# Layer 0 of a two-layer state-space and mixture model: the order of its front products, dt in fp32, and the normalised input in a buffer of its own

## The chip, the core and the metric

## The reference

Eight sequences of 512 tokens, 256 channels, fp32, go through two layers; each has a mixer and a feed-forward part with experts, with a residual and a layer normalisation behind each. The change lies in layer 0 alone. Its mixer, cut to what matters:

```python
xn = (x - mu) * rsqrt(var + LN_EPS) * ln_w + ln_b
zxbcdt = xn @ in_proj_w.T                  # z 512, xBC 640, dt 8 columns
xBC = silu(conv1d_causal(xBC, conv_w, 4 taps) + conv_b)
xs, Bm, Cm = xBC[..., :512], xBC[..., 512:576], xBC[..., 576:]
dt = softplus(dt + dt_bias)                # 8 heads
A = -exp(A_log)
# state-space scan per head: decays exp(segment sums of dt * A), pair products Cm . Bm
y = ssd(xs * dt, dt * A, Bm, Cm) + D_skip * xs
yg = y * silu(z)
yg = yg * rsqrt(mean(yg**2) + RMS_EPS) * norm_w
out = x + yg @ out_proj_w.T
# behind it: x1 = layernorm(x + out), then top-2 of 8 low-rank experts on x1, residual, layernorm
```

## The kernel before

`layer0` handles a sequence as four tiles of 128 tokens, in three stages: `front_stage` (normalise, project, convolve, dt, decays), `ssd_stage` (four chunks of the scan, gating, output projection) and `experts_stage`. Each engine has its own copy of the three. `in_turn` runs them step by step through `STEPS` ("start", 0a, 0b, ... 3b, 4a to 4d), and in each step first the scan of one sequence, then the front of the next, then the experts of the one before. So every engine has an order written by hand, and the engines meet by semaphores: `Count` counts events of a sequence, and `Banks` hands PSUM banks from use to use in a fixed list (`open` waits until the bank's previous use is drained, `read` until it is filled, `taken` until it is drained). The loop body holds two sequences.

The front of a sequence. VectorE takes the moments of four tiles ("start", L699 to L706), GpSimd raises variance to the power −0.5 (L449), and VectorE normalises into `xhat` in step 0b, with four instructions of one helper (L710). `xhat` shares its buffer with `u`, the residual sum of the sequence before, so the normalise waits until `x1` has been made from `u` (step 0a, also L710). TensorE turns `xhat` (`norm_in`, step 1a, L969), ScalarE scales it to `xn_t` and splits a rounded part `xn_hi` off, VectorE the rest `xn_lo`. In step 1b `dt_in` makes dt for four tiles with three products for each half of the channels, 24 in all, with 8 columns each, through the helper `split_product` (L933), and then the first conv block with six products of 512 columns; the same line makes the gates z. VectorE reads dt at L752, the taps are at L742, ScalarE's first tap at L577. Then come four more conv blocks (steps 2a to 3b), the row sums of dt * A (L1008), and in step 4a the sums for the decays (`decays_in`, L1000), in 4b the pair products of B and C (`pairs_in`, L1018), in 4c `first_chunk`: the transposes of B, the first chunk's inputs (L952), its segment sums (L945, L946) and its gate.

The banks: `front` has two, and its uses alternate. The list ends conv blocks, "decays", "cb". So the decays take the bank of the last but one conv block and the pair products ("cb") that of the last one, which VectorE's last taps release.

ScalarE in the tail: in 4a `decays_out` (silu of the last block L583, exponential of the decays L607, copy of the pair products L610), in 4b the copy of yg (L624) and its square (L628), which TensorE's output product of the last chunk (L1046) and GpSimd wait for. VectorE then adds the residual (L815), takes the moments of u, and `first_multiply` (L715) makes the first mix of the next scan. The moments of the experts' result v (L699) and its normalise x2 (L710, written to `xres`) stand ahead of it, behind the experts' residual (L904); `wd`, the decays times dt, is L801. The expert stage's turning of x1 is L1095 (steps 0b and 1a), its gate product L1105.

GpSimd's operations per chunk are `inputs` (L457, L462, L464) and `gated` (L506), and the kept state (L489).

Of the kernel before, what the change touches and what calls it, by code (L numbers as in the profile page):

```python
# [11 lines left out]
ALU = mybir.AluOpType  # L12
# [45 lines left out]
L0_COLS, L0_SPLIT_COLS, L1_COLS = 29824, 13600, 43200  # L58
# [153 lines left out]
def first(s, n):  # L212

    return isinstance(s.index, int) and s.index == n

def layer0(nc, keep, ctx, dram, arena, split, consts, xres):
# [28 lines left out]
    w_b = cut.take(D)  # L246
    spare = cut.take(1)
# [14 lines left out]
    u = xhat = cut.take(TILES, D)  # L262
# [37 lines left out]
    x1 = cut.take(2, TILES, D)  # L300
# [25 lines left out]
    front = banks("front", bank[0:2], [f"xn{k}" for k in range(KD)] + ["dt"] + [f"conv{m}" for m in conv_order] + ["decays", "cb"])  # L326
# [42 lines left out]
    LOADS = 10  # L369
# [22 lines left out]
    def _(sp):  # L392
# [10 lines left out]
        sp.dma_start(w_b, dram["w_b"]).then_inc(ready, 16)  # L403
        sp.dma_start(d_skip, dram["d_skip"].partition_broadcast(P)).then_inc(ready, 16)
# [130 lines left out]
    def _(act):  # L535
# [22 lines left out]
        def front_stage(s):  # L558
# [43 lines left out]

            def decays_out():
                silu(4)

# [3 lines left out]
                ps = front.read(act, s, "cb")  # L609
                front.drain(nc.scalar.copy(gm.rearrange("p j l -> p (j l)"), ps[:]), "cb")  # L610

            def first_chunk():
# [6 lines left out]
                    "3a": run_out, "3b": lambda: silus(2, 4, 4), "4a": decays_out, "4c": first_chunk}  # L619
# [56 lines left out]
    def _(dve):  # L676
# [41 lines left out]
        def front_stage(s):  # L718
# [84 lines left out]
            def first_multiply():  # L803
# [4 lines left out]
            return {"start": norm, "0b": normed, "1a": split, "1b": dt_in, "2a": lambda: other_taps(1), "2b": dt_out, "3a": run_rest,  # L808
                    "3b": lambda: other_taps(4), "4a": state_weights, "4c": first_multiply}
# [51 lines left out]
        def experts_stage(s):  # L861
# [11 lines left out]
            def normed():  # L873
                dve.wait_ge(rstd1_ready.sem, rstd1_ready.upto(s))
                normalise(lambda j: x1[:, s.par, j], lambda j: u[:, j], mv1, rstd1).then_inc(x1_ready.sem, 1)
# [26 lines left out]
            def residual(n):  # L902
                ps = exp.read(dve, s, f"ffn{n}")
                ins = nc.vector.tensor_tensor(v[:, 2 * n:2 * n + 2], ps[:].rearrange("p (j d) -> p j d", d=D),  # L904
                                              x1[:, s.par, 2 * n:2 * n + 2], ALU.add)
# [17 lines left out]
    def _(pe):  # L923
# [24 lines left out]

        def xs_in(s, j):
# [12 lines left out]
        def front_stage(s):  # L962
            def norm_in():
                for k in range(KD):
                    ps = front.open(pe, s, f"xn{k}")
                    if k == 0:
                        pe.wait_ge(xhat_ready.sem, xhat_ready.upto(s))
# [6 lines left out]

            def conv_in(n):
                m = conv_order[n]
                ps = front.open(pe, s, f"conv{m}")
                c = slice(INNER + m * P, INNER + (m + 1) * P)
                ins = split_product(ps[:], [(w_hi[:, k, c], w_lo[:, k, c]) for k in range(KD)],
# [1218 lines left out]
```

## Time and profile before

| | |
|---|---|
| median of 3 runs | 1239.4 us (1239.17 to 1240.91) |
| profiled execution | 1238.62 us, span 1236.8 us |
| TensorE products, loads | 1009.9 us (82%), 788.6 us (64%) |
| VectorE, ScalarE, GpSimd | 817.2 us (66%), 546.4 us (44%), 521.9 us (42%) |
| mean granted clock | 0.888 |

Busy times are averages over stages with different limits. Layer 0 takes the first 630 us, layer 1's mixer the next 300, its experts the last 300. In the profile a line of a helper stands for all who call it, so places are told apart by the tiles, shapes and times. An fp32 product shows as two records.

### The profile page before, as it was taken

The numbers are of one execution on the slowest core, as the hardware profiler recorded it, in microseconds if no ns is written. First come the engines' busy times: TensorE is split into PE (matmuls) and PEld (weight loads), VectorE is DVE, ScalarE is ACT, GpSimd is POOL, SyncE is SP. The second block draws the span as 40 slices with busy tenths as digits, with TensorE's granted clock in tenths as the row PEclk, the third lists the DMA queues.
The fourth block names the chain that finished last, engine by engine and source line by source line (L and its number), as shares of the span: only waits on it lengthen the run. The fifth ranks groups of instructions, "written<-read, shape, count | busy, mean of one in ns | idle before, by whom it ended". The sixth has DMA issues, their size and how long they took to land. (4 is left out here: it accounts for less than half of the span.)

```text
span 1236.8 us, 17717 instructions
## 1 busy us (share of the span) xinstructions
PE 1009.9 (82%) x5184; PEld 788.6 (64%) x5185; DVE 817.2 (66%) x1852; ACT 546.4 (44%) x775; POOL 521.9 (42%) x490
## 2 busy tenths in 40 slices
PE   2788897989889797989627788887637999999996
PEld 2556675767667575766513344444536889999996
DVE  3556687775868778586448999999842445554554
ACT  2444445354444535445126556554214344444441
POOL 2142626243262635337125767888730222222222
PEclk9778998997889899899758889888667999999998
DMA  6100000000000000000061000000025611111110
GB/s 231 23 1 14 1 14 1 5 11 0 14 0 14 1 5 10 0 14 1 0 214 64 1 1 18 17 17 17 31 73 195 223 48 34 34 34 41 33 34 5
DMA packets 31012, 46.16 MB, mean 37 GB/s; under 512 B 4653, under 2 KB 24750, under 8 KB 30704
## 3 DMA queue, kind: packets, MB, share of 16 engines
q1 hardware_dynamic: 21360, 31.47, 8.7%
q10 hardware_dynamic: 6192, 5.68, 1.9%
q0 software_dynamic: 3408, 8.43, 1.9%
q8 instruction: 19, 0.31, 0.1%
q14 instruction: 33, 0.27, 0.1%
HBM read 34.38 MB, written 11.05 MB: 37 GB/s over the span
## 5 line engine op out<-in xcount | busy, mean ns | idle before, releaser
L933 PE MATMUL l_bank<-l_split 128*128 128x512 f32 (+1 forms) x624 | 151.5, 387 | 10.3 <-DVE l_split L789 7.0
L2057 PE MATMUL moe_hidden<-l_buffers,xres 128*128 128x128 f32 x1248 | 148.6, 278 | 0.6 <-ACT xres L1988 0.6
L2057 PEld LDWEIGHTS moe_hidden<-l_buffers,xres 128*128 128x128 f32 x1248 | 145.2, 195 | 1.0 <-ACT xres L1988 1.0
L2066 PE MATMUL moe_out<-l_buffers 128*128 x624 | 141.0, 379 | 0.0
L933 PEld LDWEIGHTS l_bank<-l_split 128*128 128x128 f32 x624 | 112.0, 208 | 39.4 <-issue 15.4
L2066 PEld LDWEIGHTS moe_out<-l_buffers 128*128 128x128 f32 x624 | 115.6, 190 | 14.2
L1756 PE MATMUL l_bank<-l_buffers 128*128 128x512 f32 x192 | 102.7, 686 | 23.0 <-DVE l_buffers L1570 11.5
L742 DVE SCALAR_TENSOR_TENSOR l_buffers<-l_bank,l_buffers 128x511 f32<-128x511 f32 (+2 forms) x120 | 89.0, 748 | 37.0 <-ACT l_buffers L577 34.2
L1994 ACT ACTIVATE l_buffers<-l_buffers 128x1024 f32<-128x1024 f32 x39 | 41.2, 1057 | 159.2 <-DVE l_buffers L2012 159.2
L1958 POOL TENSOR_TENSOR l_buffers<-l_buffers 128x1 f32<-128x1 f32 x39 | 22.2, 570 | 186.8 <-DVE l_buffers L2028 186.8
L1046 PE MATMUL l_bank<-l_buffers 128*128 128x256 f32 x256 | 76.8, 452 | 18.4 <-ACT l_buffers L624 14.1
L506 POOL TENSOR_TENSOR l_buffers<-l_buffers 128x512 f32<-128x512 f32 x32 | 60.7, 1897 | 66.4 <-DVE l_buffers L832 66.0
L1756 PEld LDWEIGHTS l_bank<-l_buffers 128*128 128x128 f32 x192 | 41.6, 225 | 72.8 <-issue 53.5
L1046 PEld LDWEIGHTS l_bank<-l_buffers 128*128 128x128 f32 x256 | 55.3, 227 | 43.8 <-ACT l_buffers L624 13.2
L1988 ACT COPY xres<-l_buffers 128x2048 f32 x39 | 73.8, 1892 | 18.6 <-issue 18.0
L457 POOL TENSOR_TENSOR l_buffers<-l_buffers 128x512 f32<-128x512 f32 x32 | 34.2, 1069 | 111.1 <-ACT l_buffers L552 111.1
L1068 PEld LDWEIGHTS l_bank<-l_buffers 128*128 128x128 f32 x512 | 64.5, 204 | 25.5 <-issue 21.2
L2012 DVE TENSOR_TENSOR l_buffers<-moe_hidden,l_buffers 128x1024 f32<-128x1024 f32 x39 | 47.7, 1224 | 44.2 <-PE moe_hidden L2057 44.2
L1068 PE MATMUL l_bank<-l_buffers 128*128 128x64 f32 x512 | 68.8, 291 | 1.9 <-DVE l_buffers L715 1.5
L556 ACT ACTIVATE l_buffers<-l_bank 128x512 f32<-128x512 f32 x32 | 19.2, 599 | 109.1 <-PE l_bank L933 109.0
L577 ACT ACTIVATE l_buffers<-l_bank,l_buffers 128x512 f32<-128x512 f32 x40 | 31.1, 776 | 74.6 <-PE l_bank L933 74.6
L2020 DVE TENSOR_TENSOR l_buffers<-moe_out,l_buffers 128x256 f32<-128x256 f32 x39 | 16.6, 425 | 67.6 <-PE moe_out L2066 67.6
(263 smaller groups left out, 2192.2 us busy)
## 6 DMA issues: line engine op xcount, KB each, us to landing
l_buffers<-in_w SPq DMA_DIRECT2D x16, 1024.0 KB, 6.2
l_buffers<-slots ACTq DMA_DIRECT2D x39, 129.0 KB, 2.2
xres<-in_x SPq DMA_DIRECT2D x1, 3584.0 KB, 17.0
l_buffers<-in_w_in SPq DMA_DIRECT2D x1, 1160.0 KB, 8.1
l_buffers<-in_tables SPq DMA_DIRECT2D x1, 1032.0 KB, 6.5
l_buffers<-l_buffers SPq DMA_DIRECT2D x8, 128.0 KB, 2.2
l_split<-l_own_hi SPq DMA_DIRECT2D x8, 128.0 KB
l_split<-l_own_lo SPq DMA_DIRECT2D x8, 128.0 KB
```

What stands on the lines that cost most here:

```text
L457: nc.gpsimd.tensor_tensor(x_dt[:, j % 2].rearrange("p (h d) -> p h d", h=HEADS), x, spread(dt[:, s.par, j], 2, HEADDIM), ALU.mult).then_in ...
L506: nc.gpsimd.tensor_tensor(yg[:, j % 2], y[:, j % 2], z[:, j % 2], ALU.mult).then_inc(yg_ready.sem, 1)
L742: ins = nc.vector.scalar_tensor_tensor(out=a[:, back:], in0=ps[:, 0:SEQ - back], scalar=conv_w[:, m, TAPS - 1 - back:TAPS - back], in1=a[: ...
L933: ins = mm(ps, a, b, start=(i == 0), stop=(i + 1 == len(pairs)))
L1046: ins = mm(ps[:, 0:D], yg_t[:, j % 2, k], w_out[:, k], start=(k == 0), stop=(k == INNER // P - 1))
L1068: ins = mm(ps[:, c], mix[:, j % 2, h], x_dt[:, j % 2, c], start=True, stop=True)
L1756: ins = mm(ps[:], w_in[:, k, m * P:(m + 1) * P], xc[:, s.par, k], start=(k == 0), stop=(k == KD - 1))
L1988: nc.scalar.copy(w1_now[:, s.par], weights[:, bass.ds(e * EXPERT_COLS, KD * FF)]).then_inc(w1_ready.sem, 1)
L1994: nc.scalar.activation(h_t[:, s.par], h_t[:, s.par], ACT.Gelu_apprx_tanh).then_inc(gelu_ready.sem, 1)
L2012: nc.vector.tensor_tensor(h_t[:, s.par], hidden_t[s.par][:].rearrange("p (f t) -> p f t", f=FFB), spread(b1[:, bass.ds(e * FFB, FFB)], 2, ...
L2057: ins = mm(hidden_t[s.par][:, f * P:(f + 1) * P], w1_now[:, s.par, k * FF + f * P:k * FF + (f + 1) * P], x_t[:, s.par, k], start=(k == 0), ...
L2066: ins = mm(outs[s.par][:, 0:D], h_t[:, s.par, f], weights[:, bass.ds(e * EXPERT_COLS + (KD * FF + f * D), D)], start=(f == 0), stop=(f == ...
```

## The change

- A buffer `xhat` of its own (`u` keeps the other). The normalise of the input moves on VectorE from step 0b to 0a, ahead of x1's, and no longer waits for x1. `x1` has one buffer instead of two.
- dt comes from eight fp32 products of `xn_t` and `w_dt`, a new fp32 load of the dt columns of the input projection (the number of awaited loads goes from 10 to 11). Between the tiles stand the products of the first conv block, two behind each tile from the second on; the wait for the split input is behind the first tile.
- The order of the front's bank uses ends "cb", "decays". TensorE makes pair products and the transposes of B in 4a, the decays in 4b; ScalarE makes silu and the copy of the pair products in 4a, the decays' exponential in 4b, behind yg's copy and square; VectorE makes `wd` in 4b.
- `keep_running`: four products of 512 columns into a bank that the next product overwrites, ahead of three waits: in `norm_in` (not in the first sequence), in `pairs_in`, and in the output product of the last chunk.

```diff
@@
-L0_COLS, L0_SPLIT_COLS, L1_COLS = 29824, 13600, 43200
+L0_COLS, L0_SPLIT_COLS, L1_COLS = 29840, 13600, 43200
...
+    w_dt = cut.take(KD, HEADS)
...
-    u = xhat = cut.take(TILES, D)
+    u, xhat = cut.take(TILES, D), cut.take(TILES, D)
...
-    x1 = cut.take(2, TILES, D)
+    x1 = cut.take(TILES, D)
...
-    front = banks("front", bank[0:2], [f"xn{k}" for k in range(KD)] + ["dt"] + [f"conv{m}" for m in conv_order] + ["decays", "cb"])
+    front = banks("front", bank[0:2], [f"xn{k}" for k in range(KD)] + ["dt"] + [f"conv{m}" for m in conv_order] + ["cb", "decays"])
...
-    LOADS = 10
+    LOADS = 11
@@ SyncE
         sp.dma_start(w_b, dram["w_b"]).then_inc(ready, 16)
+        sp.dma_start(w_dt, dram["w_in"].rearrange("(k p) n -> p k n", p=P)[:, :, INNER + CONV:]).then_inc(ready, 16)
         sp.dma_start(d_skip, dram["d_skip"].partition_broadcast(P)).then_inc(ready, 16)
@@ ScalarE
+            def last_silu():
+                silu(4)
+                ps = front.read(act, s, "cb")
+                front.drain(nc.scalar.copy(gm.rearrange("p j l -> p (j l)"), ps[:]), "cb")
+
             def decays_out():
-                silu(4)
-
                 ps = front.read(act, s, "decays")
...
-                ps = front.read(act, s, "cb")
-                front.drain(nc.scalar.copy(gm.rearrange("p j l -> p (j l)"), ps[:]), "cb")
...
-                    "3a": run_out, "3b": lambda: silus(2, 4, 4), "4a": decays_out, "4c": first_chunk}
+                    "3a": run_out, "3b": lambda: silus(2, 4, 4), "4a": last_silu, "4b": decays_out, "4c": first_chunk}
@@ VectorE
             def normed():
-                if not (first(s, 0) or first(s, 1)):
-
-                    dve.wait_ge(x1_ready.sem, x1_ready.upto(s, -1))
                 dve.wait_ge(rstd_ready.sem, rstd_ready.upto(s))
...
-            return {"start": norm, "0b": normed, "1a": split, "1b": dt_in, "2a": lambda: other_taps(1), "2b": dt_out, "3a": run_rest,
-                    "3b": lambda: other_taps(4), "4a": state_weights, "4c": first_multiply}
+            return {"start": norm, "0a": normed, "1a": split, "1b": dt_in, "2a": lambda: other_taps(1), "2b": dt_out, "3a": run_rest,
+                    "3b": lambda: other_taps(4), "4b": state_weights, "4c": first_multiply}
@@ TensorE
+        def keep_running(ps):
+
+            for i in range(4):
+                mm(ps[:], ident_r, spread(below, 1, 4), start=True, stop=True)
...
                     if k == 0:
+                        if not first(s, 0):
+                            keep_running(ps)
                         pe.wait_ge(xhat_ready.sem, xhat_ready.upto(s))
...
             def dt_in():
-                pe.wait_ge(xn_split.sem, xn_split.upto(s))
+                for k in range(KD):
+                    front.taken(pe, s, f"xn{k}")
                 ps = front.open(pe, s, "dt")
-                c = slice(INNER + CONV, PROJ)
+                conv = front.open(pe, s, f"conv{conv_order[0]}")
+                pairs = conv_pairs(conv_order[0])
                 for j in range(TILES):
-                    t = slice(j * P, (j + 1) * P)
-                    ins = split_product(ps[:, j * HEADS:(j + 1) * HEADS],
-                                        [(xn_hi[:, s.par, k, t], xn_lo[:, s.par, k, t]) for k in range(KD)],
-                                        [(w_hi[:, k, c], w_lo[:, k, c]) for k in range(KD)])
-                front.fill(ins, "dt")
-                conv_in(0)
+                    for k in range(KD):
+                        ins = mm(ps[:, j * HEADS:(j + 1) * HEADS], xn_t[:, k, j * P:(j + 1) * P], w_dt[:, k],
+                                 start=(k == 0), stop=(k == KD - 1))
+                    if j + 1 == TILES:
+                        front.fill(ins, "dt")
+                    if j == 0:
+                        pe.wait_ge(xn_split.sem, xn_split.upto(s))
+                    else:
+                        for i in range(2 * j - 2, 2 * j):
+                            ins = mm(conv[:], *pairs[i], start=(i == 0), stop=(i + 1 == len(pairs)))
+                front.fill(ins, f"conv{conv_order[0]}")
...
                 ps = front.open(pe, s, "cb")
+                keep_running(ps)
                 pe.wait_ge(c_moved[s.par], s.half * 16 + 16)
...
-            def first_chunk():
                 ps = ssd.open(pe, s, "b_tok")
...
                 ssd.fill(ins, "b_tok")
+
+            def first_chunk():
...
-                    "3b": lambda: conv_in(4), "4a": decays_in, "4b": pairs_in, "4c": first_chunk}
+                    "3b": lambda: conv_in(4), "4a": pairs_in, "4b": decays_in, "4c": first_chunk}
...
                 ps = ssd.open(pe, s, f"out{j}")
+                if j == TILES - 1:
+                    keep_running(ps)
                 ssd.taken(pe, s, f"yg{j}")
```

## Rows read from the trace of the kernel before

**Rows 1.** Stretches, two whole sequences: us, busy time per engine, PEclk granted clock, DMA

```profile
281.00:354.60 73.60, 66.09 (x320) 52.16 (x320) 53.62 (x122) 33.60 (x53) 31.08 (x31) 0.84 0.04 6
...
426.70:495.00 68.30, 58.44 (x320) 46.21 (x320) 52.27 (x122) 33.38 (x53) 30.94 (x30) 0.95 0.04 6
```

**Rows 2.** Waits of TensorE, second to last front: us in total, times, longest

```profile
PE l_bank L969 <- DVE l_buffers L710: 23.0, 7, 4.6
```

**Rows 3.** Timeline, VectorE from 270.9 us: start us, us, instruction, idle and its end

```profile
270.86 1.41 DVE L699 BATCH_NORM_STATS2 l_buffers<-xres 128x6 f32 x4 [1.30 <-issue]
...
272.83 1.38 DVE L710 TENSOR_SCALAR l_buffers<-l_buffers 128x256 f32<-128x256 f32 x4
...
276.46 4.50 DVE L710 TENSOR_SCALAR l_buffers<-xres,l_buffers 128x256 f32 x4
```

**Rows 4.** Timeline, GpSimd, same stretch

```profile
272.96 1.29 POOL L449 TENSOR_TENSOR l_buffers<-l_buffers 128x4 f32<-128x4 f32 x1 [1.52 <-DVE l_buffers L706]
...
277.40 1.09 POOL L464 TENSOR_TENSOR l_buffers<-l_buffers 128x512 f32<-128x512 f32 x1
```

**Rows 5.** Timeline, TensorE, same stretch

```profile
274.98 0.60 PE L1095 MATMUL l_bank<-consts,l_buffers 128*128 128x128 f32 x4
...
281.02 1.67 PE L969 MATMUL l_bank<-consts,l_buffers 128*128 128x128 f32 x8 [4.08 <-DVE l_buffers L710]
```

**Rows 6.** Timeline, TensorE: dt behind one gate product, and the experts' gates

```profile
226.35 1.84 PE L1105 MATMUL l_bank<-l_buffers 128*128 128x8 f32 x16
...
291.51 2.96 PE L933 MATMUL l_bank<-l_split 128*128 128x512 f32 x25
```

**Rows 7.** Stretches at half clock behind dt and in the tail

```profile
295.00:305.30 10.30, 10.30 (x38) 8.94 (x36) 6.27 (x17) 3.96 (x6) 2.05 (x2) 0.50 0.00 0
332.60:339.40 6.80, 5.67 (x17) 4.79 (x18) 5.02 (x20) 2.16 (x7) 2.04 (x4) 0.50 0.00 0
```

**Rows 8.** Timeline, VectorE: reading of dt, taps of the second block

```profile
225.05 0.19 DVE L752 TENSOR_TENSOR l_buffers<-l_bank,l_buffers 128x32 f32<-128x32 f32 x1 [3.48 <-PE l_bank L933]
...
233.44 2.31 DVE L742 SCALAR_TENSOR_TENSOR l_buffers<-l_bank,l_buffers 128x511 f32<-128x511 f32 x3
...
305.94 0.75 DVE L742 SCALAR_TENSOR_TENSOR l_buffers<-l_bank,l_buffers 128x511 f32<-128x511 f32 x1 [1.62 <-ACT l_buffers L577]
```

**Rows 9.** Timeline, VectorE: tails of two sequences

```profile
257.89 0.68 DVE L904 TENSOR_TENSOR l_buffers<-l_bank,l_buffers 128x512 f32<-128x512 f32 x1
...
268.35 1.21 DVE L715 TENSOR_TENSOR l_buffers<-l_buffers 128x1024 f32<-128x1024 f32 x1
...
330.40 0.68 DVE L904 TENSOR_TENSOR l_buffers<-l_bank,l_buffers 128x512 f32<-128x512 f32 x1
...
332.85 1.40 DVE L699 BATCH_NORM_STATS2 l_buffers<-l_buffers 128x6 f32<-128x256 f32 x4
...
336.40 1.39 DVE L710 TENSOR_SCALAR xres<-l_buffers 128x256 f32 x4 [1.52 <-POOL l_buffers L449]
...
341.46 1.64 DVE L715 TENSOR_TENSOR l_buffers<-l_buffers 128x1024 f32<-128x1024 f32 x1 [0.41 <-ACT l_buffers L546]
```

**Rows 10.** Timeline, ScalarE in the tail

```profile
331.16 1.28 ACT L607 ACT_TABLE_LOAD   x1
...
333.07 0.60 ACT L624 COPY l_buffers<-l_bank 128x512 f32<-128x512 f32 x1
```

**Rows 11.** Timeline, TensorE in the tail

```profile
327.95 0.75 PE L1000 MATMUL l_bank<-l_buffers,consts 128*128 128x32 f32 x6
...
330.61 1.15 PE L1018 MATMUL l_bank<-l_buffers 64*128 64x128 f32 x8 [1.43 <-DVE l_buffers L742]
333.73 3.78 PE L1046 MATMUL l_bank<-l_buffers 128*128 128x256 f32 x8 [1.97 <-ACT l_buffers L624]
...
340.13 1.56 PE L933 MATMUL l_bank<-l_split 128*128 128x512 f32 x6
```

**Rows 12.** Timeline, SyncE at the start

```profile
4.26 1.70 SPq L402 DMA_DIRECT2D l_buffers<-in_w_g  x1
```

More of the change, by code:

```diff
@@ L874, in normed @@
                 dve.wait_ge(rstd1_ready.sem, rstd1_ready.upto(s))
-                normalise(lambda j: x1[:, s.par, j], lambda j: u[:, j], mv1, rstd1).then_inc(x1_ready.sem, 1)
+                normalise(lambda j: x1[:, j], lambda j: u[:, j], mv1, rstd1).then_inc(x1_ready.sem, 1)
             def best_two():
@@ L904, in residual @@
                 ins = nc.vector.tensor_tensor(v[:, 2 * n:2 * n + 2], ps[:].rearrange("p (j d) -> p j d", d=D),
-                                              x1[:, s.par, 2 * n:2 * n + 2], ALU.add)
+                                              x1[:, 2 * n:2 * n + 2], ALU.add)
                 exp.drain(ins, f"ffn{n}")
@@ L973, in norm_in, with conv_pairs @@
                     pe.wait_ge(w_split, 4)
+            def conv_pairs(m):
+                c = slice(INNER + m * P, INNER + (m + 1) * P)
+                return [(a, b) for k in range(KD)
+                        for a, b in ((w_hi[:, k, c], xn_hi[:, s.par, k]), (w_hi[:, k, c], xn_lo[:, s.par, k]),
+                                     (w_lo[:, k, c], xn_hi[:, s.par, k]))]
             def conv_in(n):
@@ L977, in conv_in @@
                 ps = front.open(pe, s, f"conv{m}")
-                c = slice(INNER + m * P, INNER + (m + 1) * P)
-                ins = split_product(ps[:], [(w_hi[:, k, c], w_lo[:, k, c]) for k in range(KD)],
-                                    [(xn_hi[:, s.par, k], xn_lo[:, s.par, k]) for k in range(KD)])
+                pairs = conv_pairs(m)
+                for i, (a, b) in enumerate(pairs):
+                    ins = mm(ps[:], a, b, start=(i == 0), stop=(i + 1 == len(pairs)))
                 front.fill(ins, f"conv{m}")
             def dt_in():
-                pe.wait_ge(xn_split.sem, xn_split.upto(s))
+                for k in range(KD):
+                    front.taken(pe, s, f"xn{k}")
                 ps = front.open(pe, s, "dt")
-                c = slice(INNER + CONV, PROJ)
+                conv = front.open(pe, s, f"conv{conv_order[0]}")
+                pairs = conv_pairs(conv_order[0])
                 for j in range(TILES):
-                    t = slice(j * P, (j + 1) * P)
-                    ins = split_product(ps[:, j * HEADS:(j + 1) * HEADS],
-                                        [(xn_hi[:, s.par, k, t], xn_lo[:, s.par, k, t]) for k in range(KD)],
-                                        [(w_hi[:, k, c], w_lo[:, k, c]) for k in range(KD)])
-                front.fill(ins, "dt")
-                conv_in(0)
+                    for k in range(KD):
[9 more added lines that the diff above has]
+                front.fill(ins, f"conv{conv_order[0]}")
             def decays_in():
@@ L1095, in x1_in @@
                         ins = nc.tensor.transpose(ps[:, (j * KD + k) * P:(j * KD + k + 1) * P],
[L1096 removed]
+                                                  x1[:, 2 * n + j, k * P:(k + 1) * P], ident)
                 exp.fill(ins, f"x1_{n}")
```

1 line of the change is left out of this document (removed).

## The prediction

> **What bounds the kernel now.** I read the views in this order: length and clock of whole sequences by stretch, TensorE's longest waits, then the timelines around each place that the diff touches, with the granted clock there. Layer 0 fills the first half of the span. From the second sequence on, one takes about 70 us from `norm_in` to the next `norm_in`, with TensorE busy most of the time and VectorE, next, for some 53 us [rows 1]. TensorE's mean clock is 0.84 in one sequence and 0.95 in another, and the first is 5.3 us longer. The clock has two levels, full and half; so 0.84 over 73.6 us is 23.6 us at half and some 11.8 us of lost work, and 0.95 over 68.3 us is 6.8 us at half and 3.4 lost.
>
> The largest wait of TensorE is that of the turning of the normalised input, L969, behind VectorE's normalise, L710: 23.0 us in seven sequences [rows 2]. VectorE takes the moments of the next input, normalises x1, handles chunk 0, and only then normalises the input, in 4.50 us for four instructions, where the same four for x1 took 1.38 [rows 3]. GpSimd works through `inputs` and `gated` beside the slow four [rows 4]. TensorE starts at 281.02, after 4.08 us without work [rows 5].
>
> Two more places matter. The 24 small `dt` products take, with one gate product, 2.96 us [rows 6] and end at 294.47; right behind them the clock is at half for 10.3 us [rows 7]. From there to the taps of the second conv block it is 11.4 us, but 8.4 in the sequence before (225.05 to 233.44 [rows 8]). And in the tail, the last taps end where L904 starts, at 330.40 [rows 9]. ScalarE then loads a table for the decays ahead of the copy of yg [rows 10]; TensorE waits 1.43 and 1.97 us, starts the last output product at 333.73 and needs 3.78 us for it [rows 11], at half clock [rows 7].
>
> I cut a sequence into five legs: `norm_in` to the end of dt; dt to the second block's taps; those to the end of the last taps, a chain of VectorE that the diff does not touch; the last taps to M, the end of the next sequence's first `multiply`; and M to the next `norm_in`.
>
> **The change, leg by leg.** *dt.* Out go 24 products of 8 columns: 2.96 less one wide product of 0.26 (six take 1.56 [rows 11]), 2.7 us. In come eight fp32 products, in the trace 16 records like the 16 of the gates, which take 1.84 us at full clock [rows 6]: 0.9 us less. Four of the first conv block's products now stand between them, so dt is complete after 1.84 + 1.0, as late as before, but that block 0.5 us behind it instead of 1.5. Its taps and all of VectorE behind them come about 0.9 us earlier: 8.4 becomes 7.5. Where the clock falls it was 11.4. The wide products leave no 2.7 us of small products alone, but the gates' 1.84 still follow. I take 7.7, nearer to the fast row, against the mean of 9.9: 2.2 us saved (bounds 0.9, with the clock as before, and 3.9). That the fp32 input is ready before its split parts hides nothing, as TensorE comes to dt some 10 us after `norm_in`.
>
> *Tail.* The decays, not the pair products, now need the bank that the last taps release. From the decays' start to the output product TensorE worked 333.73 − 327.95 − 1.43 − 1.97 = 2.4 us [rows 11]; add 0.6 for the moved transposes of B (four, as the turning) and twice about 1.0 for four overwritten products, and the output product starts at 333.0 without a wait, and at full clock takes half of 3.78: done by 334.9, not 337.5. ScalarE's silu ends at 331.16, the pairs' and yg's copies take 0.60 each [rows 10], so yg is there at 332.4, before TensorE asks; the second burst costs 0.6 there, under cover of what follows. Next late is VectorE. The table load, 1.28, and the decays' exponential come behind yg's square, which I put at 0.9: 334.9, and `wd` at 335.1. The moments of v can start at 331.1 and x2 3.55 us behind them, as before (332.85 to 336.40 [rows 9]): 334.7, so `wd` is late by 0.4. Then x2 1.39, residual about 0.5, moments 2.0 [rows 3], multiply 1.21: M at 340.2, 9.8 us behind the taps. Before it was 12.7 here and 11.7 in the sequence before [rows 9]. Against the mean of 12.2: 2.4 us. Bounds: 3.2, if `wd` hides, and −0.7 if all this runs at half clock (each burst 2.0, output 3.78, M some 12.3 behind the taps).
>
> *M to `norm_in`.* The normalise of the input now waits for GpSimd's inverse deviation, which is there at 274.25, 3.4 us behind the start of the moments at 270.86 [rows 3, 4]. GpSimd goes straight on with three multiplications of chunk 1. Beside such operations, of 1.09 each [rows 4], four normalise instructions took 4.50; with three of them, three instructions wait and the fourth does not: 3 × 1.09 + 0.35 = 3.6. x1 follows in 1.4 and is ready 8.4 us behind the moments' start, at 279.3; y of chunk 0, its state and multiply are queued behind that on VectorE. But TensorE needs x1 for L1095 at 274.98, ahead of `norm_in` [rows 5]: **the wait does not go, it moves to x1.** After it come the work that was done ahead of the old wait, 281.02 − 4.08 − 274.98 = 2.0, and four overwritten products, 1.0, then `norm_in`, with its input long there: 282.3 against 281.02, 1.2 us lost. The own buffer frees nothing more, since the old wait was on VectorE's own earlier instruction. The next in line, `gated` on GpSimd for y of chunk 0, has to reach TensorE only behind `norm_in` and a second L1095, over 3 us later. Bounds: 0, if the first instructions come before GpSimd's, and 5.2 lost in the rival below.
>
> The Trainium skill (SBUF — State Buffer, Terms) says that VectorE and GpSimd hold the port pair that they share exclusively, for a whole instruction. Strictly taken each of the three would wait for a whole operation and then run for 0.35 of its own, and `norm_in` would come another 1 us later; the rows show 4.50 for four beside operations of 1.09, and I keep the row.
>
> *First leg.* From `norm_in` to the end of dt it is 13.5 us here [rows 5, 6], and nothing in it is touched but what stands in front. I leave it, with 1 us lost to 2 gained.
>
> *Once.* w_dt's load stands on SyncE's queue ahead of d_skip, own_first and the rest of x, and the start waits for the first two. w_g's, of the same shape of small pieces, held SyncE for 1.70 us [rows 12]. Between 0, as earlier loads are still moving, and 1.7; I take 0.9. The single x1 buffer costs nothing: its next write is a sequence away. No other transfer and no GpSimd step is moved.
>
> **Sum.** dt 7 × 2.2, and 0.9 for the first sequence, of which I have no row at full clock; tail 7 × 2.4, and 1.0 for the first, which has no output product; `norm_in` 7 × −1.2; start −0.9: 16.3 + 17.8 − 8.4 − 0.9 = 24.8 us. The profiled execution took 1238.6 us (span 1236.8) and becomes 1213.8; the median of the runs is 0.8 above it, so I forecast **1214 us**.
>
> **Rivals.** *The clock holds throughout.* For it speaks that each half-clock stretch stands behind a wait or small products, and that the change puts wide products there; against it, that x1's wait has none. It returns the mean loss, (11.8 + 3.4)/2 = 7.6 us a sequence, of which the sum has about 2.5, and of which I leave 1.7 to stretches where VectorE ends last anyway: 24.8 + 7 × 3.4 = 48.6, 1191 us. The Trainium skill (TensorE: Matmul & The Clock Gate, Why this matters for your kernels) advises leaving no idle gaps between bursts of products so that throughput does not drop inside a kernel; by that rule the result would be nearer to this rival.
>
> *The clock does not hold.* Then the overwritten products do not do what they are for: dt 0.9, tail −0.2 (middle of −0.7 and 0.3), `norm_in` −1.2 to −2.0 with products at half clock. That is −0.9 a sequence, 7 times, with 1.0 for start and first sequence gained: 1245 us; with half of the tail's gain kept, 1236.
>
> *x1 becomes the bound (slower).* Place: step 0a, where x1's normalise is now behind the input's. If both run beside GpSimd, 3.4 + 4.5 + 4.5 = 12.4, and `norm_in` is 15.4 behind the moments instead of 10.2: 5.2 us more. TensorE, idle for some 8 us, then restarts at half clock for a stretch like that behind dt, 10.3 us: 5.1 us. Less the gains of 4.6 it is 5.7 × 7 = 40 us, of which I keep two thirds, as the clock falls behind this wait at present too: 1266 us. It decides once x1 comes over 3.4 us later than I have it. Against it: GpSimd has only three operations ready, as `gated` waits for y, which VectorE issues behind x1.
>
> **Chances.** Forecast (1196 to 1230) 0.68; clock holds 0.12; clock does not hold 0.11, about a third of it each way; x1 the bound 0.09. A measurement of this kernel can tell about 0.2%, 2.5 us, from no change. Faster 0.68 + 0.12 + 0.04 = 0.84; same 0.04; slower 0.12. The range takes in the first rival and much of the second: 1189 to 1238.
>
> **What would show it.** Right: L969 follows the new products without a wait and L1095 waits for L710 instead, 3 to 5 us; the last output product no longer waits and takes about 2 us; taps to M in 9 to 10.5 us; dt to second taps in 7.5 to 8.5. Wrong: half clock behind dt or the last taps in most sequences; L1095 waiting 7 us or more; or no wait there, the input's normalise taking 0.35 us an instruction.

## The result, and the profile after

The changed kernel takes 1192.67 us (median of four runs, 1189.59 to 1193.87) against 1239.98 of the kernel before (four runs): a ratio of 0.9614, 95% interval 0.9594 to 0.9635. It is 47 us faster, where 25 were forecast. The 1192.67 lie outside the 1196 to 1230 that had the chance of 0.68, and inside the full range, 1189 to 1238, only because that took in the rival in which the clock holds. The profiled execution took 1192.23 us, with a span of 1190.4 and a mean granted clock of 0.924 (0.888 before).

The page of the changed kernel, busy times and the line of the granted clock:

```profile
PE 981.7 (82%) x5212; PEld 766.8 (64%) x5213; DVE 803.9 (68%) x1852; ACT 545.1 (46%) x775; POOL 525.8 (44%) x490
...
PEclk9899999989999999998578988887759999999999
```

TensorE is busy for 28 us less. A slice of the clock's line is 29.8 us; of the first eighteen, all in layer 0, only two are below 9. The same shows in whole sequences. Stretches of the changed kernel, columns as in [rows 1]: two sequences, then what stands behind dt, the tail, and the rest of a wait ahead of `norm_in`:

```profile
257.90:322.60 64.70, 57.56 (x325) 45.06 (x324) 51.00 (x122) 32.24 (x53) 28.58 (x28) 1.00 0.04 7
322.60:390.80 68.20, 59.63 (x325) 46.92 (x324) 51.61 (x122) 34.65 (x55) 32.55 (x32) 0.95 0.04 7
270.00:281.00 11.00, 11.00 (x72) 8.63 (x70) 9.31 (x28) 7.04 (x11) 2.79 (x4) 1.00 0.00 0
301.70:311.80 10.10, 8.48 (x48) 6.68 (x46) 8.55 (x30) 6.34 (x12) 6.24 (x8) 1.00 0.00 0
250.60:257.40 6.80, 4.33 (x15) 3.78 (x16) 4.64 (x9) 2.86 (x4) 4.28 (x4) 0.51 0.00 0
```

Both stretches that were at 0.50 [rows 7] have a clock of 1.00. What is left at half clock in these two sequences is one stretch of 6.8 us, at 383.8, at the new place of the wait; the last line above, from 250.6, shows the same place two sequences earlier.

The five legs of the prediction, worked out from the starts of `norm_in`, of dt's reading, of the taps and of the first `multiply` in the timelines, as means of the second to the seventh sequence, in us:

| leg | before | after | change | forecast |
|---|---|---|---|---|
| 1 `norm_in` to dt | 13.74 | 12.11 | −1.63 | 0 |
| 2 dt to second taps | 9.67 | 7.07 | −2.60 | −2.2 |
| 3 to the end of the last taps | 24.06 | 24.06 | 0 | 0 |
| 4 last taps to M | 11.96 | 9.49 | −2.47 | −2.4 |
| 5 M to next `norm_in` | 11.02 | 12.08 | +1.06 | +1.2 |
| sequence | 70.45 | 64.81 | −5.64 | −3.4 |
| of it at half clock | 15.5 | 2.8 | −12.7 | |

Over all eight sequences that is 15.3 us less in leg 1, 18.0 in leg 2, 0.2 in leg 3, 16.6 in leg 4, 2.4 more in leg 5, a start 0.9 later and 1.2 less behind the last M: 48.0 us of layer 0. Its end can be read from one row in each trace, the first turning of layer 1; in the changed kernel

```profile
590.04 1.94 PE L1769 MATMUL l_bank<-consts,l_buffers 128*128 128x128 f32 x8 [14.79 <-ACT l_buffers L1432]
```

and in the kernel before

```profile
638.07 1.94 PE L1745 MATMUL l_bank<-consts,l_buffers 128*128 128x128 f32 x8 [14.79 <-ACT l_buffers L1408]
```

So 48.0 us came out of layer 0, and layer 1, whose code is the same, took 1.6 us longer (598.7 to 600.4 up to the end of the span).

Now the places. In the changed kernel the helpers' lines are L713 (normalise), L702 (moments), L718 (multiply); `norm_in` is L976, x1's turning L1119, the bursts L952, dt L1004 and its conv products L1012, the output product L1070. The longest wait of TensorE:

```profile
PE l_bank L1119 <- DVE l_buffers L713: 23.7, 7, 7.5
...
PE l_bank L933 <- DVE l_buffers L815: 5.9, 6, 1.5
```

Of the seven, 7.5 is behind the last front; the six others are 0.65 to 4.34. VectorE at the crossing of two sequences, as [rows 3]:

```profile
244.93 1.41 DVE L702 BATCH_NORM_STATS2 l_buffers<-xres 128x6 f32 x4 [1.46 <-issue]
...
248.09 3.54 DVE L713 TENSOR_SCALAR l_buffers<-xres,l_buffers 128x256 f32 x4 [1.13 <-POOL l_buffers L451]
251.55 1.37 DVE L713 TENSOR_SCALAR l_buffers<-l_buffers 128x256 f32<-128x256 f32 x4
252.84 0.68 DVE L832 TENSOR_TENSOR l_buffers<-l_bank,l_buffers 128x512 f32<-128x512 f32 x1
```

GpSimd beside it, as [rows 4]:

```profile
248.02 1.04 POOL L459 TENSOR_TENSOR l_buffers<-l_buffers 128x512 f32<-128x512 f32 x1
249.02 1.09 POOL L464 TENSOR_TENSOR l_buffers<-l_buffers 128x512 f32<-128x512 f32 x1
250.07 1.08 POOL L466 TENSOR_TENSOR l_buffers<-l_buffers 128x512 f32<-128x512 f32 x1
```

And TensorE, as [rows 5] and [rows 11]: the same crossing, dt, the tail:

```profile
253.07 1.09 PE L1119 MATMUL l_bank<-consts,l_buffers 128*128 128x128 f32 x4 [4.34 <-DVE l_buffers L713]
...
256.51 1.55 PE L952 MATMUL l_bank<-l_split 128*128 128x512 f32 x4
257.90 1.04 PE L976 MATMUL l_bank<-consts,l_buffers 128*128 128x128 f32 x8
...
266.94 0.95 PE L1004 MATMUL l_bank<-l_buffers 128*128 128x8 f32 x8
267.75 0.72 PE L1012 MATMUL l_bank<-l_split 128*128 128x512 f32 x2
...
302.87 1.17 PE L952 MATMUL l_bank<-l_split 128*128 128x512 f32 x4
303.88 1.89 PE L1070 MATMUL l_bank<-l_buffers 128*128 128x256 f32 x8
...
308.60 1.66 PE L933 MATMUL l_bank<-l_split 128*128 128x512 f32 x6 [1.46 <-DVE l_buffers L815]
...
319.70 0.66 PE L1119 MATMUL l_bank<-consts,l_buffers 128*128 128x128 f32 x4 [2.22 <-DVE l_buffers L713]
```

`norm_in` follows the burst without a wait, and x1's turning has the wait instead. The output product starts without a wait 2.2 us behind the last taps, whose end is the start of L904 at 301.69, and takes 1.89 us instead of 3.78. One small wait is new: the gate product at 308.60 needs the bank that the residual of the last output product releases. M is at 311.75, the end of this row of VectorE, 10.0 behind the taps:

```profile
301.69 0.68 DVE L904 TENSOR_TENSOR l_buffers<-l_bank,l_buffers 128x512 f32<-128x512 f32 x1
...
305.96 2.19 DVE L713 TENSOR_SCALAR xres<-l_buffers 128x256 f32 x4
...
310.52 1.23 DVE L718 TENSOR_TENSOR l_buffers<-l_buffers 128x1024 f32<-128x1024 f32 x1
```

### The profile page after: what moved, and what is told of

It reads as the page before. It is cut to its first block and busy times, and to the rows that moved or that the text cites. A ratio compares the mean times of both kernels' runs of the same rounds, so it can differ in the third digit from the quotient of the medians.

```text
span 1190.4 us, 17777 instructions
## 1 busy us (share of the span) xinstructions
PE 981.7 (82%) x5212; PEld 766.8 (64%) x5213; DVE 803.9 (68%) x1852; ACT 545.1 (46%) x775; POOL 525.8 (44%) x490
## 5 line engine op out<-in xcount | busy, mean ns | idle before, releaser
L508 POOL TENSOR_TENSOR l_buffers<-l_buffers 128x512 f32<-128x512 f32 x32 | 76.8, 2401 | 81.2 <-DVE l_buffers L832 80.9
L1780 PEld LDWEIGHTS l_bank<-l_buffers 128*128 128x128 f32 x192 | 41.1, 222 | 67.7 <-issue 53.6
L1092 PEld LDWEIGHTS l_bank<-l_buffers 128*128 128x128 f32 x512 | 59.6, 191 | 24.1 <-issue 19.3
L1070 PE MATMUL l_bank<-l_buffers 128*128 128x256 f32 x256 | 62.6, 387 | 8.8 <-DVE l_buffers L821 8.8
L1092 PE MATMUL l_bank<-l_buffers 128*128 128x64 f32 x512 | 63.8, 278 | 2.8 <-DVE l_buffers L718 2.1
L1070 PEld LDWEIGHTS l_bank<-l_buffers 128*128 128x128 f32 x256 | 46.5, 190 | 28.5 <-DVE l_buffers L821 20.2
L459 POOL TENSOR_TENSOR l_buffers<-l_buffers 128x512 f32<-128x512 f32 x32 | 33.6, 1050 | 65.8 <-ACT l_buffers L554 65.8
L2044 DVE TENSOR_TENSOR l_buffers<-moe_out,l_buffers 128x256 f32<-128x256 f32 x39 | 16.6, 425 | 67.2 <-PE moe_out L2090 67.2
L558 ACT ACTIVATE l_buffers<-l_bank 128x512 f32<-128x512 f32 x32 | 19.2, 599 | 92.3 <-PE l_bank L933 92.2
L933 PE MATMUL l_bank<-l_split 128*128 128x512 f32 x192 | 56.0, 428 | 5.9 <-DVE l_buffers L815 5.9
L451 POOL TENSOR_TENSOR l_buffers<-l_buffers 128x1 f32<-128x1 f32 (+1 forms) x56 | 48.3, 863 | 26.9 <-DVE l_buffers L709 23.9
```

Of the source, the lines that this page charges most:

```text
L451: nc.gpsimd.tensor_tensor(out, given, minus_half[:, 0:given.shape[1]], ALU.pow).then_inc(out_ready.sem, 1)
L508: nc.gpsimd.tensor_tensor(yg[:, j % 2], y[:, j % 2], z[:, j % 2], ALU.mult).then_inc(yg_ready.sem, 1)
L933: ins = mm(ps, a, b, start=(i == 0), stop=(i + 1 == len(pairs)))
L1070: ins = mm(ps[:, 0:D], yg_t[:, j % 2, k], w_out[:, k], start=(k == 0), stop=(k == INNER // P - 1))
L1092: ins = mm(ps[:, c], mix[:, j % 2, h], x_dt[:, j % 2, c], start=True, stop=True)
L1780: ins = mm(ps[:], w_in[:, k, m * P:(m + 1) * P], xc[:, s.par, k], start=(k == 0), stop=(k == KD - 1))
```

## The experiments

Three questions: which part of the change moves which leg; what holds the clock behind the wait ahead of `norm_in`; and whether that wait can go. Each kernel is the changed kernel with one edit, unless it says otherwise. The table has the ratio to the kernel before on the same chip, the start of layer 1 as above, the length of a sequence and its time at half clock (means as above), from one profiled execution each. No bursts, before with bursts, normalise back and x1 first ran on another chip than the rest.

| kernel | median us (range) | ratio, 95% | layer 1 starts | sequence | half clock |
|---|---|---|---|---|---|
| changed again | 1191.9 (1190.9 to 1193.2) | 0.962 [0.955, 0.968] | 591.3 | 65.1 | 2.8 |
| no bursts | 1194.2 (1193.3 to 1197.6) | 0.965 [0.957, 0.974] | 591.7 | 65.1 | 4.6 |
| no front burst | 1191.8 (1188.1 to 1193.9) | 0.960 [0.954, 0.966] | 588.5 | 65.0 | 5.6 |
| before, with bursts | 1230.7 (1221.7 to 1244.4) | 0.995 [0.991, 1.000] | 627.8 | 69.8 | 10.2 |
| normalise back | 1198.8 (1192.0 to 1203.9) | 0.970 [0.960, 0.979] | 586.6 | 63.7 | 2.3 |
| normalise back, no bursts | 1213.7 (1204.2 to 1219.2) | 0.977 [0.969, 0.985] | 611.0 | 67.6 | 8.0 |
| dt back | 1212.7 (1208.8 to 1214.6) | 0.979 [0.972, 0.986] | 609.7 | 67.0 | 8.0 |
| dt in one piece | 1192.6 (1186.2 to 1199.4) | 0.963 [0.957, 0.970] | 589.1 | 64.9 | 3.4 |
| tail order back | 1212.6 (1212.0 to 1213.6) | 0.979 [0.972, 0.986] | 606.8 | 66.9 | 6.3 |
| x1 first | 1182.4 (1181.1 to 1183.7) | 0.955 [0.947, 0.963] | 581.6 | 63.5 | 2.3 |
| x1 first, no front burst | 1183.2 (1179.8 to 1188.4) | 0.954 [0.948, 0.961] | 579.6 | 63.1 | 0.6 |
| x1 and first y first | 1169.2 (1166.7 to 1170.7) | 0.942 [0.936, 0.948] | 572.3 | 62.0 | 1.7 |

**The changed kernel itself again**, beside the undone parts, so that they are compared on one chip. No edit.

> The changed kernel itself, unaltered, beside the three that take parts of it back, on the same chip. 1190 to 1195 us; legs as in its first profile: 12.1, 7.5, 24.5, 9.5 to 10.0, and 10.9 to 14.5 us from M to the next input's turning.

It repeats the result, legs included. Tail order back, dt back, and normalise back without bursts ran beside it and are compared with it.

**The order of the tail undone**, with the bursts kept: banks, ScalarE, VectorE and TensorE.

```diff
-... + ["cb", "decays"])
+... + ["decays", "cb"])
-"4a": last_silu, "4b": decays_out
+"4a": decays_out                        # silu, decays, copy of the pair products
-"4b": state_weights
+"4a": state_weights
-"4a": pairs_in, "4b": decays_in
+"4a": decays_in, "4b": pairs_in         # transposes of B back in 4c
```

> The changed kernel with the tail's old order: decays ahead of the pair products on every engine, the bank list ending decays, pairs, the transposes of B behind the last output product; the bursts stay at their waits. Theory that the tail's gain is the order, since the pairs wait for the bank of the last taps and the copy of yg for the table load: last taps to M goes from 9.5 to 10.0 back to 11.3 to 12.6 us, eight times: 1205 to 1216 us. Rival, that the bursts make the tail short by keeping the clock: the leg grows by less than 1 us: 1192 to 1200 us.

It costs 20.7 us, as the theory had it; in the profiled executions 15.5 of that lie ahead of layer 1. Leg 4 goes from 9.5 to 11.25 and no other leg by more than 0.3. ScalarE and TensorE in a tail of this kernel, whose last taps end at 309.4 (L902, the line of L904 here, starts there):

```profile
312.31 0.59 ACT L625 COPY l_buffers<-l_bank 128x512 f32<-128x512 f32 x1
...
312.95 1.99 PE L1067 MATMUL l_bank<-l_buffers 128*128 128x256 f32 x8
```

The copy of yg starts 2.9 us behind the taps and the output product 3.6; in the changed kernel the product starts at 2.2. The order is what brings M forward, by 1.75 us. The clock is another matter: the product takes 1.99 us here and in three more of the seven sequences, and 2.39 to 2.48 in the other three.

**dt undone**: 24 split products, the conv block behind them.

```diff
-                    for k in range(KD):
-                        ins = mm(ps[:, j * HEADS:(j + 1) * HEADS], xn_t[:, k, j * P:(j + 1) * P], w_dt[:, k],
...
+                    ins = split_product(ps[:, j * HEADS:(j + 1) * HEADS],
...
+                conv_in(0)
```

> The changed kernel with dt from 24 split products again and the first conv block behind them, nothing between. Theory that the dt part also gives the clock: the half-clock stretch behind dt comes back in most sequences, dt to the second taps goes from 7.5 to between 8.4 and 11.6 us: 1200 to 1218 us. Rival, that the clock behind dt is held by what else the change does: 8.4 us in every sequence, 0.9 us times 7: 1197 to 1200 us.

It costs 20.8 us. Leg 2 goes from 7.07 to 9.23, from the third sequence on 8.4 to 11.6; leg 1 stays at 12.0. Two stretches behind dt in this kernel:

```profile
208.90:215.80 6.90, 6.90 (x28) 6.29 (x27) 4.39 (x12) 2.31 (x3) 0.89 (x1) 0.51 0.00 1
345.40:355.70 10.30, 10.30 (x38) 9.03 (x37) 6.11 (x16) 4.37 (x6) 2.05 (x2) 0.50 0.00 1
```

TensorE is busy for all of both, at half clock: what stands ahead of them is the small products, not a wait. They do not do it each time: in the fifth and the seventh sequence the clock is full behind them and the leg is 8.4. In the profiled executions dt undone costs 18.5 us ahead of layer 1.

**dt in fp32, in one piece**, the conv block behind it.

```diff
-                    if j == 0:
-                        pe.wait_ge(xn_split.sem, xn_split.upto(s))
-                    else:
-                        for i in range(2 * j - 2, 2 * j):
...
+                pe.wait_ge(xn_split.sem, xn_split.upto(s))
+                for i, (a, b) in enumerate(pairs):
```

> The changed kernel with the eight fp32 dt products in one piece and the first conv block's six behind them, nothing between. Theory that the wide products between the small ones keep the clock behind dt: half-clock stretches come back there in some sequences, dt to the second taps grows from 7.5 to 8.5 us or more in the mean, and the taps come later by what stands behind dt: 1198 to 1210 us. Rival, that fewer small products (16 records for 24) are enough: dt is read 1 us earlier and the conv block is complete when it is now, the leg is about 8.4 counted from the earlier reading, the sum unchanged: 1190 to 1195 us.

The same time. Leg 1 is 0.9 shorter and leg 2 0.9 longer (11.17 and 8.00), as dt is read earlier and the conv block ends when it did. So the rival holds: what helps is eight fp32 products in place of 24 split ones, whether by their number or by their type the runs don't separate. Wide ones between them do nothing that can be measured.

**The bursts**: all three left out, then the one in `norm_in` alone, then all three put into the kernel before.

```diff
-                        if not first(s, 0):
-                            keep_running(ps)
...
-                keep_running(ps)
...
-                if j == TILES - 1:
-                    keep_running(ps)
```

> The changed kernel (1192.7 us) without any of its three bursts of four overwritten products; everything else stays. Clock theory: the bursts are what holds TensorE's clock behind the moved wait and in the tail; without them half-clock stretches come back there (3 to 10 us of half clock in most sequences, the changed kernel has 0 to 7), the leg from the last taps to M grows from 9.5 to 10.0 us to 11 or 12 and the leg from the input's turning to dt from 12.1 to 13 to 16 us: 1205 to 1225 us. Order theory: the gain is from the moved products and the shorter dt alone, and a burst of about 1 us is only a cost where nothing hides it; without them the leg from M to the input's turning falls by 1.0 us in each of seven sequences: 1182 to 1187 us.

> The changed kernel without the burst ahead of the input's turning; the two in the tail stay. Theory from the runs so far, that the wide segment products behind the moved wait keep the clock and the burst stands in for them only where the move is undone: M to the input's turning falls by 0.9 us in seven sequences, the leg to dt grows by up to 0.7 as without any burst: 1188 to 1193 us. Rival, that this burst is needed: the leg to dt 13 us or more: 1196 to 1205 us.

> The kernel before (1239.4 us) with the three bursts alone, at the same three waits; order, dt and buffers as before. Clock theory: two of the bursts lie in waits that are there anyway (4 us ahead of the input's turning, 2 us ahead of the last output product), so they cost nothing and bring the clock back to full behind these waits; the stretch behind dt stays at half where it was: 1215 to 1230 us. Order theory: no gain, within 3 us of 1239.4, or up to 7 us slower.

Without them the changed kernel takes 2.3 us more than with them, and without the front one 0.1 less, both inside the intervals, though more time is at half clock. Neither theory's range holds the 1194.2: leg 5 is 0.9 shorter, leg 1 0.7 and leg 4 0.5 longer. In the kernel before they give 0.5%, with an interval that ends at no change, so the clock theory missed there too.

What they do for the clock differs by place. The last output product in the kernel without bursts, then with bursts in the kernel before:

```profile
303.06 1.99 PE L1065 MATMUL l_bank<-l_buffers 128*128 128x256 f32 x8 [0.77 <-ACT l_buffers L627]
```

```profile
330.01 1.99 PE L1056 MATMUL l_bank<-l_buffers 128*128 128x256 f32 x8
```

In the kernel before it takes 3.5 to 3.8 us. So here the new order is enough without bursts, in all seven sequences (in five of seven with the normalise back in 0b as well), and the bursts without the order in six of seven. That leg 4 is longer without them is not the clock: x2 takes 2.92 us there against 2.19, as GpSimd's `inputs` start 0.7 us earlier beside it.

Ahead of `norm_in` the burst is not enough in the kernel before:

```profile
275.64 1.97 PE L976 MATMUL l_bank<-consts,l_buffers 128*128 128x128 f32 x8 [3.65 <-DVE l_buffers L710]
```

The turning runs at half clock, and leg 1 is 17.9 us. It is 16.7 and 13.2 behind waits of 2.42 and 3.59 us in two other sequences, 11.9 behind three of 2.1, and 13.94 in the mean, against 13.74 without bursts.

**The normalise back in step 0b**, with the new buffer.

```diff
-            return {"start": norm, "0a": normed, ...
+            return {"start": norm, "0b": normed, ...
```

> The changed kernel with VectorE's normalise of the input back in step 0b, behind x1's normalise and chunk 0; it keeps its own buffer. Theory that the move only shifts the wait: x1 is no longer late, TensorE waits 3 to 4 us for the input again, behind the burst, and the leg from M to the input's turning falls by about 1 us (12.1 to 11.0) with the clock as in the changed kernel: 1185 to 1190 us. Rival, that the move is what keeps the clock, since the wide segment products now come right behind the wait instead of the turnings: the leg from the input's turning to dt grows from 12.1 to 13.5 to 16.7 us as in the kernel before: 1196 to 1215 us.

The median is 6.9 us higher, but the runs lie from 1192.0 to 1203.9, and in the profiled execution, the fastest, layer 0 is shorter than in the changed kernel. By its time the run fits the rival, by its legs the theory. Whether the move alone gains or loses stays open. What it does in the legs can be read: leg 5 is 11.24 instead of 12.08, but 13.4 instead of 9.6 in the first sequence. The wait is back ahead of `norm_in`; in this kernel

```profile
256.42 1.09 PE L976 MATMUL l_bank<-consts,l_buffers 128*128 128x128 f32 x8 [2.24 <-DVE l_buffers L713]
```

and the clock holds behind it all the way to dt:

```profile
256.40:268.30 11.90, 11.88 (x71) 9.42 (x72) 5.55 (x8) 5.95 (x10) 7.88 (x7) 1.00 0.00 0
```

**The normalise back in 0b and no bursts** (both edits above; dt and the tail are as in the changed kernel).

> The changed kernel without any burst and with the input's normalise back in step 0b, so the kernel before with the tail's order, the fp32 dt and the buffers alone. Theory that these two parts carry nearly all of the gain: 1187 to 1202 us, the legs 7.5 for dt and 9.5 to 10.7 for the tail, and the wait for the input back at its old place. Rival, that bursts or the move are needed and each stood in for the other so far: half clock behind the wait in most sequences, the leg from the input's turning to dt 13 to 17 us: 1205 to 1222 us.

The rival's range holds it. By the medians each missing alone cost 2 and 7 us, both missing cost 21.8; the runs of the three kernels (up to 1197.6, up to 1203.9, from 1204.2) don't overlap, though on two chips. `norm_in` in this kernel, and a stretch behind it:

```profile
267.01 1.09 PE L974 MATMUL l_bank<-consts,l_buffers 128*128 128x128 f32 x8 [4.09 <-DVE l_buffers L713]
```

```profile
268.20:278.50 10.30, 10.30 (x32) 6.47 (x30) 4.71 (x7) 4.85 (x9) 4.22 (x6) 0.50 0.00 0
```

Leg 1 is 14.27 here; 12.8 without the bursts alone, 11.85 without the move alone, 13.74 in the kernel before. So beside the new tail and dt either shortens leg 1, as far as one trace of each shows. Why is not isolated. The burst also takes its 1 us out of the wait: with it the waits ahead of `norm_in` are 1.25 to 2.3 us from the third sequence on, here 3.2 to 4.5. In the kernel before, whose waits with the burst reach 3.65 us, the burst alone did not shorten the leg. And without the front burst some 0.9 us of leg 1 is not the clock: the leg is 13.1 there in sequences without any half clock (x1 first, no front burst).

**x1's normalise at "start"**, ahead of the moments' result and the input's normalise, to take away the wait that the change had moved.

```diff
-            return {"0a": normed, "1b": best_two, ...
+            return {"start": normed, "1b": best_two, ...
```

> The changed kernel with VectorE's normalise of x1 moved to step start, right behind the moments of the new input and so ahead of the input's normalise. Theory that x1 is what TensorE now waits for: x1 is ready 3.4 us behind the start of the moments instead of 8.4, while GpSimd still works on the inverse deviation of the input, and the input's normalise starts as early as now; TensorE no longer waits for x1 (2.2 us in some sequences, 4.3 in others), and the input is there 7 us behind the moments, when TensorE has done turning of x1, segments and burst: 2 to 4.5 us less in each of six or seven sequences, 1170 to 1178 us. Rival, that something else is next in line at once (yg from GpSimd, the mix, or the input itself by more contention with GpSimd): 1186 to 1194 us.

All its runs lie under those of the changed kernel, by about half of what was expected; neither range holds the 1182.4. The wait at L1119 is gone, but TensorE now stops one step later, at the transposes of the third chunk; in this kernel

```profile
249.20 1.12 PE L957 MATMUL l_bank<-consts,l_buffers 128*128 128x128 f32 x4 [3.25 <-DVE l_buffers L832]
```

They need the bank that y of the first chunk releases, and that instruction stands on VectorE behind the input's normalise:

```profile
243.69 1.38 DVE L713 TENSOR_SCALAR l_buffers<-l_buffers 128x256 f32<-128x256 f32 x4
245.15 3.40 DVE L713 TENSOR_SCALAR l_buffers<-xres,l_buffers 128x256 f32 x4
248.46 0.68 DVE L832 TENSOR_TENSOR l_buffers<-l_bank,l_buffers 128x512 f32<-128x512 f32 x1
```

**The same without the front burst.**

> The kernel with x1's normalise at step start (1182.4 us) and without the burst ahead of the input's turning. There the wait stands ahead of the third chunk's inputs, L957, and the burst lies behind it. If the burst is only a cost: 0.9 us less in seven sequences, 1175 to 1179 us. If it is what keeps the clock when the wait is short: 1182 to 1190 us.

No difference: leg 5 is 1.2 shorter and leg 1 0.9 longer.

**x1's normalise at "start", and the first chunk's y ahead of the input's normalise.**

```diff
-            return {"0a": normed, "1b": best_two, ...
+            return {"start": normed, "1b": best_two, ...
...
+            def first_y():
+                y_chain.begin(s)
+                dve.wait_ge(x_d_ready.sem, x_d_ready.upto(s, 1))
+                add_y(0)                # taken out of chunk(0)
...
-            steps = {"4c": last}
+            steps = {"4c": last, "0a": first_y}
```

> The kernel with x1's normalise at step start, and with the first chunk's y also ahead of the input's normalise, as TensorE waits 1.2 to 3.3 us for the bank that y releases (L957 behind L832). Theory: y releases the bank 4 us behind the start of the moments instead of 7.7, the wait at L957 goes, the input is normalised by 8.5 us beside a GpSimd that no longer pauses, and the turning follows the burst with a wait under 1 us: 1172 to 1180 us. Rival: the input is now late by GpSimd's gated, which can run at once, and the wait returns at the input's turning: 1181 to 1190 us.

1169.2 us, 22.8 us or 1.9% under the changed kernel on the same chip; it beats both kernels, and is 3 us under the theory's range. VectorE in this kernel:

```profile
304.42 1.38 DVE L713 TENSOR_SCALAR l_buffers<-l_buffers 128x256 f32<-128x256 f32 x4
305.72 0.68 DVE L820 TENSOR_TENSOR l_buffers<-l_bank,l_buffers 128x512 f32<-128x512 f32 x1
306.32 3.94 DVE L713 TENSOR_SCALAR l_buffers<-xres,l_buffers 128x256 f32 x4
```

and TensorE, without a wait from the gate product to `norm_in`:

```profile
307.52 2.19 PE L938 MATMUL l_bank<-l_split 128*128 128x512 f32 x6
309.55 0.60 PE L1124 MATMUL l_bank<-consts,l_buffers 128*128 128x128 f32 x4
309.98 0.60 PE L962 MATMUL l_bank<-consts,l_buffers 128*128 128x128 f32 x4
...
312.27 1.04 PE L981 MATMUL l_bank<-consts,l_buffers 128*128 128x128 f32 x8
```

Leg 5 is 9.1 instead of 12.1. In two of the sequences a wait of 1.2 to 1.4 us at `norm_in` is left.

## Why the prediction was right, and which steps of it failed

- **Leg 2, dt.** Forecast 7.7 against 7.5 in the third sequence and all later ones; 18.0 us in all against 16.3. With dt undone it goes back. That conv products stand between the small ones does not matter: in one piece legs 1 and 2 have the same sum, 19.2, and the clock holds behind dt there too.
- **Leg 4, the tail.** Forecast M 9.8 behind the taps, measured 9.5 to 10.0 from the third sequence on, and 16.6 us in all against 17.8. The output product came at 2.2 instead of 2.6 and took 1.89 as forecast. In this tail x2 took 0.8 us longer than the 1.39 that I had for it, which used up these 0.4 and a little more; in the tails with 9.5 it took 1.38. The full clock of the output product was forecast with the bursts; the new order has it without them.
- **Leg 5, the moved wait.** The wait did move to x1. The normalise of the input took 3.54 us against 3.6, and x1 was ready 8.0 behind the start of the moments against 8.4; per sequence it cost 1.06 in the mean against 1.2, and that is luck: the leg is 10.9 in four of the six sequences and 14.4 to 14.5 in two, where the forecast had one kind, 12.7. The wait was 3 to 5 us, as forecast, in two sequences alone, and 0.65 to 2.5 in the other four. The long kind has 1.4 us of idle VectorE ahead of the moments (244.93, 1.46, put down to no other engine), and half clock behind the wait. **Missed here**: the term was taken seven times. The first sequence has no x1, so there the move took the wait away and gave 3.9 us, from 13.5 to 9.6; in all, leg 5 lost 2.4 us, not 8.4.
- The Trainium skill (SBUF — State Buffer, Terms) has the shared port pair held for a whole instruction, which read strictly would have put x1 1 us later. The rows agree with the milder price: four instructions ended 0.5 us behind the last of the three GpSimd operations, which took 1.04 to 1.09.
- **Start.** 0.9 later, as forecast (14.9 to 15.8), which shows little: in the other kernels with the new load the first turning starts anywhere from 14.0 to 16.2.
- **Leg 1, the step that failed.** "I leave it, with 1 us lost to 2 gained" put 0 for what measured 1.63 a sequence, 4.5 in the last and 1.0 in the first: 15.3 us, over two thirds of the 21.6 by which the forecast fell short; leg 5 makes 6.0 more. The leg had 16.6 to 16.7 us in three sequences of the kernel before, and has at most 12.2 from the second sequence on now. The prediction read the leg in one sequence, 13.5, and did not see the three slow ones, whose price was the clock behind the old wait. Behind the moved wait the clock is at half too (6.8 us in the sequences with 4.3 us of wait, none in those with 2.2), but it is back before `norm_in`, so leg 1 is spared. Of the 6.8 us the wait itself covers over 2.
- **The rivals.** "The clock holds throughout", 1191 us, came nearest. It was held off because x1's wait has no product in it; that was the wrong place to look, as with the moved wait the half clock falls on other work and is over before `norm_in`. Half clock fell from 15.5 to 2.8 us a sequence. What keeps the clock is shown for dt (undone, it falls again) and for the output product (order or bursts, in most sequences); for `norm_in` it stays in part open, as a burst was enough beside the new tail and dt and not in the kernel before. The Trainium skill (TensorE: Matmul & The Clock Gate, Why this matters for your kernels) asks for no idle gaps between bursts of products. The row at 250.6 agrees with it; the half clock behind undone dt, with TensorE busy for 10.30 of 10.30 us, stands behind small products and no gap.
- "The clock does not hold" fell with the two stretches at 1.00. "x1 becomes the bound" fell with 8.0 us, under its point of 3.4 later. The wait of the gate product at 308.60 was not foreseen; VectorE's `multiply` ends last there.
- **Parts against the whole.** Tail order, dt, and move with bursts cost 20.7, 20.8 and 21.8 us when undone: 63 together, the change gave 47. At the start of layer 1, in the profiled executions, they cost 15.5, 18.5 and 19.7: 53.7 together, against 46.8 to 48.0. So over half of the excess is not in layer 0, and there the parts nearly add up. In the legs they separate: leg 4 to the tail's order, leg 2 to dt, leg 1 to move and bursts, beside the other two parts.

## What to carry to other kernels

Cut the period into legs and read each leg in every period, not in one: a spread of 12 to 17 us in a leg that the change does not touch is a price that the change may take away. When a wait is moved, ask on the engine that it moved to what is queued behind it and which bank that releases; here two short steps ahead of a long one were worth as much as each of the other parts. And count a term only in the periods in which its cause exists.

## What the runs showed of the hardware

- Layer 1, whose code is the same in all, took from 595.2 to 606.3 us in the fourteen profiled executions, from its first turning to the end of the span. Differences of some us between whole kernels are better read at the end of the part that differs.
- The kernel before spread from 1230.7 to 1248.5 us over seven runs on one chip, the changed one beside it from 1190.9 to 1193.2.
- In normalise back, no bursts, a wait of 4.1 us with `norm_in` and the scan behind it brought 10.3 us at half clock of TensorE's work; in the changed kernel one of 4.3 us with a turning, segment products and a burst behind it, 4.4 us of work (253.07 to 257.4). It does not come out the same each time: another wait of 4.05 us in the first of these kernels brought 3.4 us, and in the kernel before leg 1 is 16.7 us behind a wait of 3.06 and 11.9 behind one of 3.29. So the length of the wait alone does not decide. What does was not tried further.
